# Post-norm attention and feed-forward layer on eight cores: loads, Haar evictions and first projection blocks rearranged

## The chip, the cores and the metric

The kernel runs on the 8 cores of one Trainium2 chip. Each core takes 2048 of the 16,384 tokens and shares nothing with the others but the chip's memory. The metric is the device time in microseconds of the slowest core. A core has five engines, each with its own instruction stream: TensorE (PE, matrix products into the PSUM banks), VectorE (DVE), ScalarE (ACT), GpSimd (POOL) and SyncE (SP). SP, ACT and POOL also issue DMA transfers. Streams meet only at semaphores.

## What is computed

```python
def attn(query, W_qkv, b_qkv, W_out, b_out, weight_q, weight_v):
    qkv = query @ W_qkv.T + b_qkv
    q, v = qkv[..., :D], qkv[..., 2 * D:]        # per head: [B, H, L, Dh]
    cq, cv = _haar_wavedec(q, 3), _haar_wavedec(v, 3)
    prod = [cq[j] * weight_q[:, j] * (cv[j] * weight_v[:, j]) for j in range(3)]
    prod.append(cq[3] * cv[3])
    a = prod[0]
    for d in prod[1:]:
        a = _haar_idwt_step(a, d)
    return a @ W_out.T + b_out

def ffn(x, w_gate, w_up, w_down):                # integer weights times 1/127
    return (silu(x @ wg.T) * (x @ wu.T)) @ wd.T

x = _layernorm(x + attn(x, ...))                 # x: [2, 8192, 1024] f32
x = _layernorm(x + ffn(x, ...))                  # hidden width 3072
```

The Haar transform runs along the tokens and is linear, so the kernel applies it to x before the projection: a product of each x tile with a 128x128 Haar matrix.

## The kernel before, in words

A core's 2048 tokens are 16 x tiles of 128 tokens by 1024 channels, f32, 512 KB each. The q and v weights come as 16 slabs, for each of 8 chunks of 128 output channels one for q (side 0) and one for v (side 1).

At the start these steps run per x tile t:
- SP loads it (line 326, semaphore `s_x[t]`): tiles 0 to 7 at once, tiles 8 to 15 in pairs, each pair once the v slab of chunk 2, 3, 4 or 5 has landed.
- VectorE casts it to bf16 into one of four buffers (`cast`, line 1039, `s_cast`).
- TensorE multiplies it with the Haar matrix (`haar_mm`, line 474): 8 matmuls of 128 columns, in two halves k = 2t and 2t + 1, each into one of four banks (4 to 7), `s_hm`.
- ScalarE evicts both halves to `xh` (`haar_evict`, line 781, `s_hev`).

GpSimd loads the slabs with a cast to bf16 on the way (`slab_load`, lines 363 and 364): chunks 0 and 1 at once, chunks 2 to 7 after x tile 4 has landed. Then follow the loads of the output weights and the additions of the bias to the x tiles.

The projection goes in blocks (c, u): chunk c, group u of four token tiles (512 tokens), one side into each of two banks. Blocks 0 to 3 are (0, 0), (1, 0), (0, 1), (1, 1); from block 4 on chunks 2 to 7 follow, each with groups 0 and 1. Block b uses banks 0 and 1 if it is even, 2 and 3 if odd. Blocks 0 to 3 are partly done in halves of 256 columns (`proj_half`, line 508), the rest in 512 (`proj_part`, line 488). ScalarE scales the q side (`q_evict`, lines 798 to 804, `s_q`), VectorE multiplies it with the v side (`qv_product`, lines 1069 and 1071, `s_pv`) and later runs the inverse transform (`inverse`). Block b may open its banks when block b - 2 has been read. Between the early pieces TensorE multiplies a tile of ones into bank 3, which nothing reads (`keep_busy`, line 464): 12 matmuls before the first x tile and 5, 6, 5 and 5 later.

After block 15 come grouped products for the second half of the tokens (line 518), the output projection (line 556), the norm, and the feed-forward stage (lines 654 and 661). The order on each engine is the order in which the code is written.

Of the kernel before, what the change touches and what calls it, by code (L numbers as in the profile page):

```python
# [14 lines left out]
D = 1024  # L15
# [3 lines left out]
TG = 512  # L19
# [7 lines left out]
NT = 16  # L27
# [66 lines left out]
def _build_nc():  # L94
# [70 lines left out]
    ones = at16("t_ones", o_h + 65536, TG)  # L165
    assert o_t + 12544 + 2048 <= AB
# [157 lines left out]
    def sync_prog(e):  # L324
# [3 lines left out]
        for t in range(0, 8, 1):  # L328
            x_load(t)
# [31 lines left out]
    def pool_prog(e):  # L361
# [47 lines left out]
        slab_load(0)  # L409
# [7 lines left out]
        slab_load(1)  # L417
        e.wait_ge(s_x[4], 16)
# [42 lines left out]
    def tensor_prog(e):  # L461
        def keep_busy(n):
            for _ in range(n):
                e.matmul(pb[3], ones[:, 0:128], ones, start=True, stop=True, skip_group_check=True)

        def haar_mm(t):
            e.wait_ge(s_cast, t + 1)
            for i in range(2):
                k = 2 * t + i
                if k >= 4:  # L470
                    e.wait_ge(s_hev, k - 3)
                for kk in range(4):
                    f = 128 * (4 * i + kk)
                    mm = e.matmul(pb[4 + k % 4][:, 128 * kk:128 * (kk + 1)], xbft(t)[:, f:f + 128], haar,  # L474
# [22 lines left out]
        def proj_half(b, i, si):  # L497
            c, u = BLOCKS[b]
            cols = slice(256 * i, 256 * (i + 1))
            e.wait_ge(s_hev, 8 * u + 4 * (i + 1))  # L500
            e.wait_ge(s_slab[2 * c + si], 16)
            if b >= 2 and i == 0:
                if si == 0:
                    e.wait_ge(s_q, 4 * (b - 1))
                else:
                    e.wait_ge(s_pv, 2 * (b - 1))
            for kk in range(8):
                mm = e.matmul(pb[2 * (b % 2) + si][:, cols], slabt(c, si)[:, 128 * kk:128 * (kk + 1)],  # L508
                              xh[:, 0, kk, TG * u + 256 * i:TG * u + 256 * (i + 1)],
                              start=(kk == 0), stop=(kk == 7), skip_group_check=True)  # L510
            if i == 1:
# [1138 lines left out]
```

## Time and profile before

| what | us |
|---|---|
| runs before | 629.29, 630.0, 630.0; median 630.0 |
| profiled execution, its own time | 629.25 |
| span of its slowest core (core 2) | 627.7 |
| spans of the eight cores | 625.6 to 627.7 |
| TensorE busy | 614.6 (98% of the span) |
| VectorE busy | 502.3 (80%) |
| ScalarE busy | 298.8 (48%) |
| GpSimd busy | 86.0 (14%) |

The profile is of one execution. Starts are in us from the start of the core's span. A row of a timeline is a group of equal instructions with its start, its length, and in brackets the idle time before it and what ended that. Matmuls overlap, so the length of a single group is a little more than the distance to the next start.

### The profile page before, as it was taken

Reading aid. Unit: us, or ns where it says so; the run is one execution under the profiler, and the core shown is the slowest. Engines: PE = TensorE matmul, PEld = TensorE weight load, DVE = VectorE, ACT = ScalarE, POOL = GpSimd, SP = SyncE. Lnnn points to the kernel's source line nnn. Section 1 sums busy time; section 2 is a strip of 40 time slices with the busy share of each in tenths; the row PEclk is TensorE's granted clock in tenths of the full one; section 3 lists DMA queues with packets and bytes.
Section 4 is the critical chain, followed back from the end, with each engine's and each line's share of the span. In section 5 each row is a group of like instructions: output and inputs, shape, how many; then the busy total and the mean of one; then the engine's idle time right before and its main releaser. Section 6 shows DMA issues by size and latency. Waiting matters only on the chain.

```text
span 627.7 us, 10554 instructions; the slowest of 8 cores (625.6 to 627.7 us)
## 1 busy us (share of the span) xinstructions
PE 614.6 (98%) x2973; PEld 285.0 (45%) x2973; DVE 502.3 (80%) x799; ACT 298.8 (48%) x632; POOL 86.0 (14%) x131
## 2 busy tenths in 40 slices
PE   7899999999999999999999999999999999999995
PEld 3655544444444444444444444444444444444443
DVE  2368788777978899889989997888887887899854
ACT  2535547667875555554553111265455555511212
POOL 2651000400001111011001111321100100010101
PEclk8999999999999999999999999999999999999999
DMA  7999995592514942123107031413311321001211
GB/s 186 224 235 228 163 156 88 117 152 82 100 22 153 361 150 76 68 78 123 69 1 134 7 130 66 136 67 136 134 68 68 116 86 68 1 1 55 80 69 67
DMA packets 36009, 67.82 MB, mean 108 GB/s; under 512 B 19184, under 2 KB 20208, under 8 KB 35440
## 3 DMA queue, kind: packets, MB, share of 16 engines
q0 software_dynamic: 14016, 46.14, 29.4%
q1 hardware_dynamic: 21648, 20.98, 11.3%
q8 instruction: 25, 0.41, 0.3%
q14 instruction: 32, 0.26, 0.2%
q10 hardware_dynamic: 288, 0.03, 0.0%
HBM read 45.12 MB, written 8.39 MB: 85 GB/s over the span
## 4 chain that ended last, share of the span: by engine, by line
PE 94%; DMA 3%; DVE 0%; SPq 0%; issue 0%; ACT 0%; DVEq 0%; ACTq 0%
PE pb L654 46%; PE pb L661 23%; PE pb L556 9%; PE pb L518 8%; PE pb L488 7%; DMA t_xr<-xn 3%; PE pb L508 1%; PE pb L474 1%; SPq L326 0%; DVE t_xbf L1039 0%; ACT t_yb L980 0%; DVE t_bst L1142 0%; DVE t_yb L1268 0%; ACT t_rs L809 0%; DVE t_yb L1158 0%
## 5 line engine op out<-in xcount | busy, mean ns | idle before, releaser
L654 PE MATMUL pb<-t_x1T,t_w 128*128 128x512 bf16 x768 | 174.1, 379 | 0.1
L654 PEld LDWEIGHTS pb<-t_x1T,t_w 128*128 128x128 bf16 x768 | 75.0, 98 | 91.0 <-issue 1.5
L661 PE MATMUL pb<-t_wd,t_h 128*128 128x512 bf16 x384 | 85.5, 379 | 0.0
L947 ACT ACTIVATE t_sg<-pb 128x512 f32<-128x512 f32 x96 | 57.1, 595 | 29.5 <-DVE pb L1323 29.5
L654 PE MATMUL pb<-t_tx,t_w 128*128 128x512 bf16 x288 | 66.1, 379 | 0.3
L654 PE MATMUL pb<-t_x1n,t_w 128*128 128x512 bf16 x288 | 66.1, 379 | 0.0
L661 PE MATMUL pb<-t_tf,t_hs 128*128 128x512 bf16 (+1 forms) x300 | 65.1, 370 | 0.1
L661 PEld LDWEIGHTS pb<-t_wd,t_h 128*128 128x128 bf16 x384 | 37.6, 98 | 45.3
L556 PE MATMUL pb<-t_wo,t_mix 128*128 128x512 bf16 x256 | 56.6, 379 | 0.0
L389 POOL DMA_DIRECT2D t_w<-wgu x23 | 12.9, 559 | 275.0 <-PE pb L654 185.9
L488 PE MATMUL pb<-t_xh,t_slab 128*128 128x512 bf16 x208 | 46.0, 379 | 0.0
L661 PEld LDWEIGHTS pb<-t_tf,t_hs 128*128 128x128 bf16 x300 | 29.2, 98 | 33.7 <-issue 1.6
L654 PEld LDWEIGHTS pb<-t_tx,t_w 128*128 128x128 bf16 x288 | 27.7, 98 | 35.5 <-issue 3.4
L654 PEld LDWEIGHTS pb<-t_x1n,t_w 128*128 128x128 bf16 x288 | 28.1, 98 | 34.1 <-issue 0.6
L406 POOL TENSOR_TENSOR t_yb<-t_yb,t_x1n 128x512 f32<-128x512 f32 x16 | 20.7, 1291 | 162.5 <-ACT t_yb L966 162.5
L940 ACT ACTIVATE pb<-pb 128x512 f32<-128x512 f32 x48 | 27.9, 582 | 30.4 <-PE pb L654 30.4
L556 PEld LDWEIGHTS pb<-t_wo,t_mix 128*128 128x128 bf16 x256 | 25.1, 98 | 30.2
L1323 DVE TENSOR_TENSOR pb<-pb,t_pt 128x512 f32<-128x512 f32 x48 | 32.1, 695 | 5.3 <-PE pb L654 5.1
L1336 DVE TENSOR_TENSOR t_h<-pb,t_sg 128x512 bf16<-128x512 f32 x48 | 32.8, 682 | 0.4
L928 ACT ACTIVATE t_pt<-pb 128x512 f32<-128x512 f32 x48 | 28.9, 602 | 6.6 <-PE pb L654 4.3
L1323 DVE TENSOR_TENSOR pb<-pb,t_yb 128x512 f32<-128x512 f32 x48 | 31.3, 692 | 0.7 <-PE pb L654 0.7
L915 ACT ACTIVATE t_pt<-pb 128x512 f32<-128x512 f32 x24 | 14.3, 597 | 36.7 <-PE pb L654 25.4
(125 smaller groups left out, 844.6 us busy)
## 6 DMA issues: line engine op xcount, KB each, us to landing
t_w<-wgu POOLq DMA_DIRECT2D x23, 768.0 KB, 4.0
t_xr<-xn SPq DMA_DIRECT2D x16, 512.0 KB, 14.3
t_xr<-bout POOLq DMA_DIRECT2D x16, 512.0 KB, 47.3
y<-t_yb SPq DMA_DIRECT2D x15, 512.0 KB, 2.6
t_wd<-wd POOLq DMA_DIRECT2D x4, 1536.0 KB, 9.4
t_w<-wgu POOLq DMA_DIRECT2D x23, 256.0 KB, 2.9
t_slab<-wq POOLq DMA_DIRECT2D x8, 256.0 KB, 14.3
t_slab<-wv POOLq DMA_DIRECT2D x8, 256.0 KB, 17.3
```

The source lines that it names most:

```text
L406: e.tensor_tensor(out=out, in0=out, in1=x1n[:, D * t + TG * i:D * t + TG * (i + 1)], op=ALU.add).then_inc(s_dr, 1)
L488: mm = e.matmul(pb[2 * (b % 2) + si], slabt(c, si)[:, 128 * kk:128 * (kk + 1)], xh[:, u // 2, kk, TG * (u % 2):TG * (u % 2 + 1)], start=(k ...
L518: mm = e.matmul(pb[_grp_bank(c, bank)], w[:, 128 * kk:128 * (kk + 1)], x[:, kk, :], start=(name in ("M5", "N2") and kk == 0), stop=(kk == ...
L556: mm = e.matmul(pb[_wout_bank(t, n)], mix[:, kk * TOK + 128 * t:kk * TOK + 128 * (t + 1)], wo[:, D * kk + TG * n:D * kk + TG * (n + 1)], s ...
L654: mm = e.matmul(pb[bank], w[:, 128 * kk:128 * (kk + 1)], x[:, kk, :], start=(opens and kk == 0), stop=(kk == 3), skip_group_check=True)
L661: mm = e.matmul(out, left[:, c], right[:, c], start=(opens and c == 0), stop=(c == NK - 1), skip_group_check=True)
L915: e.activation(out=part(j, i), in_=pb[GU_A["gu"[i]]], func=AF.Copy, bias=0.0, scale=1.0).then_inc(s_p5, 1)
L928: e.activation(out=part(j, 2 + i), in_=pb[(GU_A, GU_B)[i % 2][u]], func=AF.Copy, bias=0.0, scale=1.0).then_inc(s_cp, 1)
L940: e.activation(out=pb[GU_D[u]], in_=pb[GU_C[u]], func=AF.Copy, bias=0.0, scale=-1.0).then_inc(s_z, 1)
L947: e.activation(out=sg[i], in_=pb[bank], func=AF.Silu, bias=0.0, scale=S_DEQ).then_inc(s_silu, 1)
L1323: e.tensor_tensor(out=bank, in0=bank, in1=part(j, 2 + 2 * (i // 2) + 1 - i % 2), op=ALU.subtract).then_inc(s_fin, 1)
L1336: e.tensor_tensor(out=h[:, hc * 1024 + gi * TG:hc * 1024 + (gi + 1) * TG], in0=up, in1=sg[i], op=ALU.mult).then_inc(s_h, 1)
```

## The change

- SP issues, in one queue: x tiles 0 and 1, slab q of chunk 0, tile 2, slab v of chunk 0, tile 3, slab q of chunk 1, tile 4, slab v of chunk 1, tiles 5, 6, 7. The four slabs arrive as f32 (4096 bytes a partition instead of 2048) in a staging tile, and VectorE casts them (`slab_cast`). GpSimd no longer loads them. Its other slabs wait for tile 5 instead of tile 4.
- For x tiles 0 to 7 each Haar product uses banks 4 and 5. ScalarE evicts the first half, VectorE the second (`haar_evict_v`, semaphore `s_hed`).
- Block 0 uses banks 2 and 3, block 1 banks 6 and 7, block 2 banks 0 and 1, block 3 banks 2 and 3. Blocks 0 to 3 are projected in pieces of one to three token tiles (`proj_tiles`).
- The fillers go to bank 1 and are 12, then 4, 4, 3, 3 and 4.
- ScalarE's `q_evict(1)` stands ahead of `haar_evict(5)`.

The diff, cut to its core (`xh` takes the evicted tiles; `_hev` gives the count of `s_hev` after tile t):

```diff
+def _blk_bank(b):
+    return (2, 6)[b] if b < 2 else 2 * (b % 2)
+
+
+def _hev(t):
+    return t + 1 if t < 8 else 8 + 2 * (t - 7)
+
+
+def _haar_bank(k):
+    return 4 + k % (2 if k < 16 else 4)
...
+    ws32 = at32("t_ws32", o_h + 65536 + 4096, 4 * D)
...
+        def slab32_load(i):
+            e.dma_start(out=slab32(i), in_=(wq_d, wv_d)[i % 2][i // 2]).then_inc(s_slab32[i], 16)
+
+        x_load(0)
+        x_load(1)
+        slab32_load(0)
+        x_load(2)
+        slab32_load(1)
+        x_load(3)
+        slab32_load(2)
+        x_load(4)
+        slab32_load(3)
+        for t in range(5, 8):
...
-        slab_load(0)
...
-        slab_load(1)
-        e.wait_ge(s_x[4], 16)
+        e.wait_ge(s_x[5], 16)
...
-                e.matmul(pb[3], ones[:, 0:128], ones, start=True, stop=True, skip_group_check=True)
+                e.matmul(pb[1], ones[:, 0:128], ones, start=True, stop=True, skip_group_check=True)
...
-                if k >= 4:
-                    e.wait_ge(s_hev, k - 3)
+                if 2 <= k < 18:
+                    if k % 2:
+                        e.wait_ge(s_hed, k // 2)
+                    else:
+                        e.wait_ge(s_hev, k // 2)
+                elif k >= 20:
+                    e.wait_ge(s_hev, 8 + k - 19)
                 for kk in range(4):
                     f = 128 * (4 * i + kk)
-                    mm = e.matmul(pb[4 + k % 4][:, 128 * kk:128 * (kk + 1)], xbft(t)[:, f:f + 128], haar,
+                    mm = e.matmul(pb[_haar_bank(k)][:, 128 * kk:128 * (kk + 1)], xbft(t)[:, f:f + 128], haar,
...
-            e.wait_ge(s_hev, 8 * (u + 1))
+            e.wait_ge(s_hev, _hev(4 * u + 3))
             e.wait_ge(s_slab[2 * c + si], 16)
-            if b >= 2:
-                if si == 0:
-                    e.wait_ge(s_q, 4 * (b - 1))
-                else:
-                    e.wait_ge(s_pv, 2 * (b - 1))
+            if si == 0:
+                e.wait_ge(s_q, 4 * (b - 1))
+            else:
+                e.wait_ge(s_pv, 2 * (b - 1))
             for kk in range(8):
-                mm = e.matmul(pb[2 * (b % 2) + si], slabt(c, si)[:, 128 * kk:128 * (kk + 1)],
+                mm = e.matmul(pb[_blk_bank(b) + si], slabt(c, si)[:, 128 * kk:128 * (kk + 1)],
...
-        def proj_half(b, i, si):
+        def proj_tiles(b, lo, hi, si):
             c, u = BLOCKS[b]
-            cols = slice(256 * i, 256 * (i + 1))
-            e.wait_ge(s_hev, 8 * u + 4 * (i + 1))
+            cols = slice(128 * lo, 128 * hi)
+            e.wait_ge(s_hev, _hev(4 * u + hi - 1))
+            e.wait_ge(s_hed, 4 * u + hi)
             e.wait_ge(s_slab[2 * c + si], 16)
-            if b >= 2 and i == 0:
+            if b == 3 and lo == 0:
                 if si == 0:
-                    e.wait_ge(s_q, 4 * (b - 1))
+                    e.wait_ge(s_q, 4)
                 else:
-                    e.wait_ge(s_pv, 2 * (b - 1))
+                    e.wait_ge(s_pv, 2)
             for kk in range(8):
-                mm = e.matmul(pb[2 * (b % 2) + si][:, cols], slabt(c, si)[:, 128 * kk:128 * (kk + 1)],
-                              xh[:, 0, kk, TG * u + 256 * i:TG * u + 256 * (i + 1)],
+                mm = e.matmul(pb[_blk_bank(b) + si][:, cols], slabt(c, si)[:, 128 * kk:128 * (kk + 1)],
+                              xh[:, 0, kk, TG * u + 128 * lo:TG * u + 128 * hi],
                               start=(kk == 0), stop=(kk == 7), skip_group_check=True)
-            if i == 1:
+            if hi == 4:
...
-        keep_busy(5)
+        keep_busy(4)
         haar_mm(1)
-        keep_busy(6)
-        proj_half(0, 0, 0)
+        keep_busy(4)
+        proj_tiles(0, 0, 2, 0)
+        keep_busy(3)
         haar_mm(2)
-        keep_busy(5)
-        proj_half(0, 0, 1)
+        keep_busy(3)
+        proj_tiles(0, 2, 3, 0)
+        proj_tiles(0, 0, 3, 1)
         haar_mm(3)
-        keep_busy(5)
-        proj_half(0, 1, 0)
-        proj_half(0, 1, 1)
+        keep_busy(4)
+        proj_tiles(0, 3, 4, 0)
+        proj_tiles(0, 3, 4, 1)
+        proj_tiles(1, 0, 2, 0)
         haar_mm(4)
-        proj_part(1, 0)
+        proj_tiles(1, 2, 4, 0)
+        proj_tiles(2, 0, 1, 0)
+        proj_tiles(1, 0, 2, 1)
         haar_mm(5)
-        proj_part(1, 1)
+        proj_tiles(1, 2, 4, 1)
+        proj_tiles(2, 0, 1, 1)
+        proj_tiles(3, 0, 1, 0)
+        proj_tiles(3, 0, 1, 1)
         haar_mm(6)
-        proj_half(2, 0, 0)
-        proj_half(2, 0, 1)
+        proj_tiles(2, 1, 2, 0)
+        proj_tiles(2, 1, 2, 1)
         haar_mm(7)
-        proj_half(3, 0, 0)
-        proj_half(3, 0, 1)
-        proj_half(2, 1, 0)
-        proj_half(2, 1, 1)
-        proj_half(3, 1, 0)
-        proj_half(3, 1, 1)
+        proj_tiles(3, 1, 2, 0)
+        proj_tiles(3, 1, 2, 1)
+        proj_tiles(2, 2, 4, 0)
+        proj_tiles(2, 2, 4, 1)
+        proj_tiles(3, 2, 4, 0)
+        proj_tiles(3, 2, 4, 1)
...
-            for i in range(2):
+            for i in range(1 if t < 8 else 2):
...
+        q_evict(1)
         haar_evict(5)
-        q_evict(1)
...
+        def slab_cast(i):
+            e.wait_ge(s_slab32[i], 16)
+            e.tensor_copy(slabt(i // 2, i % 2), slab32(i)).then_inc(s_slab[i], 16)
...
+        def haar_evict_v(t):
+            e.wait_ge(s_hm, 2 * t + 2)
+            e.tensor_copy(xh[:, 0, 4:8, 128 * t:128 * (t + 1)], _tiles(pb[5])).then_inc(s_hed, 1)
...
-        for t in range(4):
-            cast(t)
+        cast(0)
+        haar_evict_v(0)
+        cast(1)
+        haar_evict_v(1)
+        slab_cast(0)
         alphas()
+        cast(2)
+        haar_evict_v(2)
+        slab_cast(1)
+        cast(3)
+        haar_evict_v(3)
+        slab_cast(2)
         cast(4)
+        haar_evict_v(4)
+        slab_cast(3)
+        qv_product(0)
         cast(5)
-        qv_product(0)
+        haar_evict_v(5)
         cast(6)
+        qv_product(1)
+        haar_evict_v(6)
         cast(7)
-        qv_product(1)
+        haar_evict_v(7)
```

On TensorE, from the Haar product of x tile 6 to block 4, where the full-width products of chunk 2 begin. pb is a PSUM bank; a matmul into it reads `t_xh` and a slab, a Haar product reads `t_haar` and `t_xbf`. Before:

```order
L474 MATMUL pb4<-t_haar_90,t_xbf_61 128x128 x4
L474 MATMUL pb5<-t_haar_90,t_xbf_61 128x128 x4
L508 MATMUL pb0<-t_xh_63,t_slab_66 128x256 x8
L508 MATMUL pb1<-t_xh_63,t_slab_66 128x256 x8
L474 MATMUL pb6<-t_haar_90,t_xbf_61 128x128 x4
L474 MATMUL pb7<-t_haar_90,t_xbf_61 128x128 x4
L508 MATMUL pb2<-t_xh_63,t_slab_66 128x256 x8
L508 MATMUL pb3<-t_xh_63,t_slab_66 128x256 x8
L508 MATMUL pb0<-t_xh_63,t_slab_66 128x256 x8
L508 MATMUL pb1<-t_xh_63,t_slab_66 128x256 x8
L508 MATMUL pb2<-t_xh_63,t_slab_66 128x256 x8
L508 MATMUL pb3<-t_xh_63,t_slab_66 128x256 x8
```

Ahead of these rows stood the Haar product of tile 5 and the whole v side of block 1. After, in the same place:

```order
L507 MATMUL pb4<-t_haar_90,t_xbf_61 128x128 x4
L507 MATMUL pb5<-t_haar_90,t_xbf_61 128x128 x4
L541 MATMUL pb0<-t_xh_63,t_slab_66 128x128 x8
L541 MATMUL pb1<-t_xh_63,t_slab_66 128x128 x8
L507 MATMUL pb4<-t_haar_90,t_xbf_61 128x128 x4
L507 MATMUL pb5<-t_haar_90,t_xbf_61 128x128 x4
L541 MATMUL pb2<-t_xh_63,t_slab_66 128x128 x8
L541 MATMUL pb3<-t_xh_63,t_slab_66 128x128 x8
L541 MATMUL pb0<-t_xh_63,t_slab_66 128x256 x8
L541 MATMUL pb1<-t_xh_63,t_slab_66 128x256 x8
L541 MATMUL pb2<-t_xh_63,t_slab_66 128x256 x8
L541 MATMUL pb3<-t_xh_63,t_slab_66 128x256 x8
```

From tile 6's Haar product to block 4 the pieces of blocks 2 and 3 for the tiles 4 and 5 shrank from 256 to 128 columns: tile 4's part now stands ahead of the Haar product of tile 5 or right behind it.

On VectorE, from the cast of x tile 4 to the q*v product of block 2. `t_xbf` is a cast x tile, `t_slab` a cast slab, `t_p` a q*v product. Before:

```order
L1039 CAST t_xbf_61<-t_xr_57 128x1024 x2
L1069 SCALAR_TENSOR_TENSOR t_p_81<-pb1,t_bv_55,t_q_80 128x4x16
L1071 TENSOR_TENSOR t_p_81<-pb1,t_q_80 128x4x112
L1039 CAST t_xbf_61<-t_xr_57 128x1024 x2
L1069 SCALAR_TENSOR_TENSOR t_p_81<-pb3,t_bv_55,t_q_80 128x4x16
L1071 TENSOR_TENSOR t_p_81<-pb3,t_q_80 128x4x112
```

After:

```order
L1084 CAST t_xbf_61<-t_xr_57 128x1024
L1088 CAST t_xh_63<-pb5 128x4x128
L1078 CAST t_slab_66<-t_ws32_92 128x1024
L1118 SCALAR_TENSOR_TENSOR t_p_81<-pb3,t_bv_55,t_q_80 128x4x16
L1120 TENSOR_TENSOR t_p_81<-pb3,t_q_80 128x4x112
L1084 CAST t_xbf_61<-t_xr_57 128x1024
L1088 CAST t_xh_63<-pb5 128x4x128
L1084 CAST t_xbf_61<-t_xr_57 128x1024
L1118 SCALAR_TENSOR_TENSOR t_p_81<-pb7,t_bv_55,t_q_80 128x4x16
L1120 TENSOR_TENSOR t_p_81<-pb7,t_q_80 128x4x112
L1088 CAST t_xh_63<-pb5 128x4x128
L1084 CAST t_xbf_61<-t_xr_57 128x1024
```

Each x cast now has an eviction of bank 5 behind it (tile 6's behind the product of block 1), and the last slab cast stands ahead of the first q*v product.

## Rows read from the trace of the kernel before

**Rows 1.** The page's chain that ended last, by engine, share of span

```profile
PE 94%; DMA 3%; DVE 0%; SPq 0%; issue 0%; ACT 0%; DVEq 0%; ACTq 0%
```

**Rows 2.** The chain in order of time, core 2: start, length (us), what

```profile
3.99 19.66 DMA t_xr<-xn
...
23.81 0.87 DVE t_xbf L1039
...
25.10 0.61 PE pb L474 x8
...
30.07 5.24 PE pb L508 x48
35.31 13.81 PE pb L488 x64
```

**Rows 3.** Timeline of TensorE on core 4, last pieces of the early blocks

```profile
29.45 5.40 PE L508 MATMUL pb<-t_xh,t_slab 128*128 128x256 bf16 x48
```

**Rows 4.** The same on core 5, from the Haar product of tile 5

```profile
22.58 0.61 PE L474 MATMUL pb<-t_haar,t_xbf 128*128 128x128 bf16 x8 [0.46 <-DVE t_xbf L1039]
...
27.52 5.40 PE L508 MATMUL pb<-t_xh,t_slab 128*128 128x256 bf16 x48
```

**Rows 5.** Span and mean granted TensorE clock of three cores

```profile
core 2: 627.7 us, clock 0.996
...
core 4: 627.6 us, clock 0.998
core 5: 625.6 us, clock 0.998
```

**Rows 6.** Timeline of TensorE on core 2, from tile 0 on

```profile
8.56 1.01 PE L474 MATMUL pb<-t_haar,t_xbf 128*128 128x128 bf16 x8 [2.39 <-DVE t_xbf L1039]
9.37 2.34 PE L464 MATMUL pb<-t_ones 128*128 128x512 bf16 x5
...
14.91 0.61 PE L474 MATMUL pb<-t_haar,t_xbf 128*128 128x128 bf16 x8 [0.15 <-issue]
15.36 1.24 PE L464 MATMUL pb<-t_ones 128*128 128x512 bf16 x5
16.74 1.03 PE L508 MATMUL pb<-t_xh,t_slab 128*128 128x256 bf16 x8
```

**Rows 7.** The page's DMA issues: count, KB each, median us to landing

```profile
t_xr<-xn SPq DMA_DIRECT2D x16, 512.0 KB, 14.3
...
t_slab<-wq POOLq DMA_DIRECT2D x8, 256.0 KB, 14.3
```

**Rows 8.** Timeline of VectorE on core 2: casts, q*v product, subtraction in PSUM

```profile
7.72 0.69 DVE L1039 CAST t_xbf<-t_xr 128x1024 bf16<-128x1024 f32 x1 [2.61 <-DMA t_xr<-xn]
...
20.62 0.69 DVE L1039 CAST t_xbf<-t_xr 128x1024 bf16<-128x1024 f32 x1 [1.95 <-DMA t_xr<-xn]
...
24.78 0.61 DVE L1071 TENSOR_TENSOR t_p<-pb,t_q 128x448 bf16<-128x448 f32 x1
...
46.52 0.69 DVE L1039 CAST t_xbf<-t_xr 128x1024 bf16<-128x1024 f32 x1
47.12 0.28 DVE L1069 SCALAR_TENSOR_TENSOR t_p<-pb,t_bv,t_q 128x64 bf16<-128x64 f32 x1
...
47.85 0.68 DVE L1039 CAST t_xbf<-t_xr 128x1024 bf16<-128x1024 f32 x1
...
82.30 0.70 DVE L1111 TENSOR_TENSOR pb<-pb,t_p 128x512 f32<-128x512 f32 x1 [0.98 <-PE pb L518]
```

**Rows 9.** Stretches of core 2: busy by engine, PEclk, DMA share, GB/s

```profile
3.00:7.00 4.00, 3.17 (x10) 1.05 (x8) 0.79 (x5) 1.49 (x2) 1.59 (x5) 1.00 0.85 205
8.00:20.00 12.00, 10.46 (x69) 5.80 (x69) 3.00 (x9) 4.34 (x8) 0.00 (x0) 0.86 1.00 233
20.00:23.00 3.00, 2.87 (x29) 2.36 (x29) 0.69 (x1) 1.74 (x6) 2.01 (x4) 1.00 0.99 345
8.00:10.00 2.00, 1.44 (x10) 1.13 (x11) 0.42 (x1) 0.76 (x2) 0.00 (x0) 0.61 1.03 230
10.00:12.00 2.00, 2.00 (x11) 0.89 (x9) 0.69 (x1) 0.33 (x1) 0.00 (x0) 0.53 0.99 236
```

**Rows 10.** Timeline of ScalarE on core 2, evictions of tile 2

```profile
15.39 1.09 ACT L781 ACTIVATE t_xh<-pb 128x512 bf16<-128x512 f32 x2 [2.15 <-PE pb L474]
```

**Rows 11.** GpSimd's issues of slabs 4 and 5 (lines 363, 364)

```profile
L363 POOL DMA_DIRECT2D t_slab<-wq x1: 528/528/528, 21.0 to 21.0; - x1
...
DMA to landing us min/median/max: 7.0/7.0/7.0
...
DMA to landing us min/median/max: 8.4/8.4/8.4
```

**Rows 12.** Line 326, SP's issues of x tiles 8 and 9

```profile
L326 SPq DMA_DIRECT2D t_xr<-xn x2: 328/822/1315, 30.0 to 30.4; - x2
...
DMA to landing us min/median/max: 9.0/10.8/12.6
```

More of the change, by code:

```diff
@@ L246, in _build_nc @@
     s_cast = S("x_cast")
+    s_slab32 = [S(f"slab32_{i}") for i in range(4)]
     s_hm = S("haar_mm")
     s_hev = S("haar_evicted")
+    s_hed = S("haar_evicted_vector")
     s_slab = [S(f"slab{i}") for i in range(16)]
@@ L316, in slabt, with slab32 @@
         return slab[:, 1024 * (2 * c + si):1024 * (2 * c + si + 1)]
+    def slab32(i):
+        return ws32[:, D * i:D * (i + 1)]
     def q_buf(b):
@@ L326, in x_load @@
             e.dma_start(out=xrt(t), in_=xn_d[128 * t:128 * (t + 1), :]).then_inc(s_x[t], 16)
-        for t in range(0, 8, 1):
+        def slab32_load(i):
[10 more added lines that the diff above has]
+        for t in range(5, 8):
             x_load(t)
@@ L524, in group @@
             if c == 0:
-                e.wait_ge(s_hev, 2 * NT)
+                e.wait_ge(s_hev, _hev(NT - 1))
             elif c == 1:
@@ L781, in haar_evict @@
                 e.activation(out=xh[:, t // 8, 4 * i:4 * i + 4, 128 * (t % 8):128 * (t % 8 + 1)],
-                             in_=_tiles(pb[4 + k % 4]), func=AF.Copy, bias=0.0, scale=1.0).then_inc(s_hev, 1)
+                             in_=_tiles(pb[_haar_bank(k)]), func=AF.Copy, bias=0.0, scale=1.0).then_inc(s_hev, 1)
         def q_evict(b):
@@ L787, in q_evict @@
                 e.wait_ge(s_proj, 2 * b + 1)
-                src = _tiles(pb[2 * (b % 2)])
+                src = _tiles(pb[_blk_bank(b)])
             elif b % 2 == 0:
@@ L1057, in qv_product @@
                 e.wait_ge(s_proj, 2 * b + 2)
-                vsrc = _tiles(pb[2 * (b % 2) + 1])
+                vsrc = _tiles(pb[_blk_bank(b) + 1])
             elif b % 2 == 0:
@@ L1094, in x2_sum @@
         def x2_sum(i):
-            e.wait_ge(s_hev, 2 * (12 if i == 0 else NT))
+            e.wait_ge(s_hev, _hev(11 if i == 0 else NT - 1))
             if i >= 3:
```

## The prediction

> **What bounds the kernel now.** First the chain of work that ended last: 94% of it is TensorE and 3% is DMA [rows 1]. Read in order of time, the DMA piece lies at the start: 19.66 us of x loads, then the cast of x tile 5 at 23.81, its Haar product at 25.10, and from there TensorE's own pieces without a gap; the first full-width block (block 4) starts at 35.31 [rows 2]. I call what lies before that the head. Only there does the change act.
>
> Does a shorter head shorten the kernel? The cores answer it, for they have heads of different length. The last 48 matmuls of line 508 start at 29.45 on core 4 and at 27.52 on core 5 and take 5.24 us by the chain, so the heads end at 34.7 and 32.8; on core 2 at 35.3 [rows 2, 3, 4]. The spans are 627.6, 625.6 and 627.7 us [rows 5]. What is left is 592.9, 592.8 and 592.4 us: heads 2.5 us apart, rests 0.5 apart. A microsecond off the head is a microsecond off the span, as far as the transfers behind it keep ahead (below). The slowest core, 2, sets the time, so I sum on core 2. Its execution took 629.25 us, 1.55 more than the span; the median of the runs shown is 630.0.
>
> **Units.** I count TensorE's work in the head in strips, a strip being 8 matmuls of 128 columns. The head has 8 Haar products (one strip each) and four blocks of 2 sides x 4 token tiles, 40 strips in all. From haar_mm(5) on there are 23, which take 35.31 - 25.10 = 10.2 us, 0.444 us each [rows 2]; a Haar strip alone is 0.45 (14.91 to 15.36), so narrow matmuls cost no more per column [rows 6]. Useful work of the head is then 40 x 0.444 = 17.8 us of 35.3; the rest is fillers and waiting for x.
>
> **Part 1, the loads: when tile 5 lands.** Before, ten transfers must end up to tile 5: six x tiles by SP and four slabs by GpSimd. A tile is 512 KB; a slab is written as 256 KB [rows 7]. While the two queues share the engines, 233 GB/s are moved, and tiles come 3.2 us apart (casts at 20.62 and 23.81), that is 1.6 us for each transfer [rows 8, 9]. In 20:23, with the first slabs done and mostly x moving, it is 345 GB/s [rows 9]. After, tile 5 is still the tenth transfer, now all of 512 KB: the slabs' written bytes double. At 345 GB/s a transfer takes 0.524 MB / 345 GB/s = 1.52 us. Tile 0 was cast at 7.72; nine transfers on it is 7.72 + 13.7 = 21.4 for tile 5, where before it was 23.81: 2.4 us earlier. The bounds: before, the nine took 23.81 - 7.72 = 16.1 us, 1.5 more than nine times 1.62, lost at the start; if that loss stays and the engines have a price per transfer, the gain is 0; at best the loads outrun TensorE (rival 2). The start is the weak point: 3:7 moved only 205 GB/s with x alone [rows 9]; I take most of it to lie before tile 0's late landing, which I keep. Nearest to the new state is the row 20:23 (one queue, all eight cores at work), so I take 2.4.
>
> A rule speaks against this gain: the Trainium skill, "DMA: Bandwidth & Descriptors", section "Issuing engines are not separate DMA queues", says that transfers of all issuers run on the same 16 DMA engines and interleave, and that where they are issued only saves issue time. By it tile 5, the tenth transfer in both kernels, would land when it did. The rows show a pair of queues at full DMA share and a lone one at full share with more bytes, so they don't decide it; it is rival 1.
>
> **Part 2, TensorE's order from tile 5 on.** Before, 23 strips follow the cast of tile 5, and 35.31 - 23.81 = 11.5 us pass [rows 2]. After, more of blocks 0 to 2 is done earlier, and I count 20 strips: haar 5 with 5 of projection, haar 6 with 2, haar 7 with 2, and then 8. Cast to Haar product takes about 0.95 us (core 5: cast to the product at 22.58 with TensorE idle; core 2 shows 1.29) [rows 2, 4]. 0.95 + 20 x 0.444 = 9.8.
>
> **Part 3, VectorE's new duties.** It gains four slab casts and eight evictions. A cast of 128x1024 from f32 occupies 0.60 (46.52 to 47.12) [rows 8]. The eviction of a 128x512 bank by VectorE is not in the trace; below it is the product of 448 columns out of PSUM, 0.61, above it the f32 subtraction of 512, 0.70 [rows 8]; I take 0.6, the start-to-start price. Two transfers take 3.0 us and carry cast + eviction + slab cast = 1.8, so VectorE hides up to tile 5. Behind it the order binds: cast 5 (start 0), Haar product 5 from 0.95 to 1.4, eviction 5 to 2.0, cast 6 to 2.6, the q*v product of block 1 (0.28 and 0.61 long, 0.73 together) to 3.4, then eviction 6, which waits for Haar product 6. TensorE gets there after 0.95 + 6 x 0.444 = 3.6 and ends it at 4.05; eviction 6 ends at 4.65, cast 7 at 5.25, and Haar product 7 starts at 5.3 instead of 4.95. This stall of 0.35 is new: tile 7's cast stands behind an eviction, though tile 7 landed at about 3.0. Head end: 9.8 + 0.35 + 0.1 for the many narrow pieces = 10.3 behind the cast of tile 5, against 11.5: 1.2 us gained. Each haar_mm now also waits for both evictions of the tile before, since there are two Haar banks for four; between two products stand at least 2 strips (0.9 us), and an eviction takes 0.6 and starts 0.1 after the product: 0.2 to spare at the narrowest, so nothing. ScalarE loses eight evictions (two take 1.09 [rows 10]) and is not the bound.
>
> **Part 4, is TensorE free when tile 5 comes?** Fillers cost 1.24 / 5, about 0.22 each [rows 6] (starts 15.36 to the next piece at 16.74 for five). From haar 1 to haar 2 TensorE has 3 strips and 7 fillers, 2.85 us; haar 2 to 3: 5 strips and 3 fillers, 2.87; haar 3 to 4: 5 and 4, 3.1; haar 4 to 5: 6 strips, 2.7. The loads give 2 x 1.52 = 3.04. TensorE is as fast as the loads with almost nothing over, and each late landing of a single DMA engine is handed on. I charge 0.3 us for that.
>
> **Part 5, what follows.** GpSimd's slab loads 4 to 15 now wait for tile 5 instead of tile 4: issued about 21.8 instead of 20.99. Slab 4 landed 7.0 us and slab 5 8.4 us behind their issue with two x tiles beside them [rows 11]; now at 28.8 and 30.7 at the latest, while block 4, at 21.4 + 10.3 + 0.3 = 32.0, needs the one and at 33.8, four strips on, the other: 3 us of cover each. SP's later x loads are chained to slabs 5, 7, 9 and 11, so they move by the same 0.8 or less. Tiles 8 and 9 landed 9.0 and 12.6 us behind their issue at 29.99 and 30.4 [rows 12], at 39.0 and 43.0; now at 39.8 and 43.8 at the latest. Their casts, at 46.52 and 47.85 [rows 8], move to 43.2 and 44.5. Tile 9 has the thinnest cover, 0.7 us; if it is gone, VectorE waits in that cast, and behind it the q*v product on which TensorE's banks hang.
>
> Sum on core 2: 2.4 + 1.2 - 0.3 = 3.3 us. Its own execution: 629.25 - 3.3 = 625.95. The three other runs have a median 0.75 higher; I put a part of that on top and say 626.3.
>
> **Rivals.**
> 1. The engines have a price per transfer, not per byte (the rule above). Tile 5 stays at 23.8, and the gain is 1.2 - 0.3 = 0.9 to 1.2: 628.4. For it: 1.62 and 1.52 us per transfer lie close, and part of my 2.4 is the loss at the start, which may stay. Against: once only one queue has work, 345 GB/s [rows 9]. Chance 0.16.
> 2. Loads quicker than 1.5, so that TensorE binds from haar 0 (8.56 [rows 6]): 17.8 us of strips, 18 fillers (3.9) and the stall, 8.56 + 22.05 = 30.6 against 35.3, gain 4.7: 624.9. Chance 0.07.
> 3. Slower than before: the limit is bytes. If one queue moved only the 233 GB/s of 8:20, a transfer of 512 KB would take 2.25 us, tile 5 would be cast at 7.72 + 20.25 = 28.0, the head would end at 38.3 + 0.3, 3.3 us later: 632.9. It decides from (35.3 - 10.6 - 7.7) / 9 = 1.89 us per transfer, 277 GB/s. For it: 3:7 with x alone shows 205. Against: 345 in 20:23. Chance 0.08.
> 4. The clock. Core 2 sat idle 2.39 us before haar 0 [rows 6], and then the granted clock was 0.61 in 8:10 and 0.53 in 10:12 [rows 9], the level of 1.2 GHz in part; its strip took 1.01 instead of 0.61 and five fillers 2.34 instead of 1.24. Before, the wait for x hid it. After, TensorE has nothing over (part 4), and the 1.5 us would be handed on: gain 1.8, 627.8. It can fall on any core that waits long for tile 0. Chance 0.10.
> 5. The head is shorter and something behind it takes part of it back (slabs or tile 8, 9 late): about half, 628.0. The rests of 592.4 to 592.9 speak against it. Chance 0.05.
>
> **How the numbers follow.** Forecast as summed, 625.0 to 627.4: 0.54. A measurement of this kernel can tell about 0.2%, 1.26 us, from no change, so faster means under 628.7. Faster: 0.54 + 0.07 + 0.10, most of 5 (0.04) and half of 1 (0.08), 0.83; I take 0.81 for what is not listed. Same: the rest of 1 and 5, 0.11. Slower: 0.08. The range leaves out rival 3 and the lower end of rival 2 and reaches to the upper part of 1: 624.5 to 629.0.
>
> **What would show it.** Tile 5 cast at about 21.4 on a core whose tile 0 is cast at 7.7 (18.5 to 19.5 where it is 5.0); 345 GB/s from 8 to 20; Haar product 7 waiting some 0.3 us for VectorE; block 4 some 10.3 us behind the cast of tile 5; a rest of 592 to 593 us. Wrong would be: slower casts than 1.9 us per transfer, waits of TensorE for slab casts, or a longer rest.

## The result, and the profile after

| | before | after |
|---|---|---|
| median, us | 629.74 (17 runs) | 631.27 (17 runs) |
| ratio, with its 95% interval | | 1.0024 [1.0017, 1.0031] |
| head (start of block 4), mean of 8 cores | 33.90 | 35.03 |
| what is left of the span behind it | 592.6 to 593.3 | 592.6 to 593.7 |
| x tile 5 has landed, mean | 22.45 | 22.60 |
| cast of x tile 5, mean | 22.61 | 23.88 |
| cast of x tile 7, mean | 26.67 | 28.83 |

The change makes the kernel 0.24% slower; 626.3 us and a gain of 3.3 us were forecast. Executions in a slower state of the chip, which falls on either kernel (709.08 us is one of the 17 of before), are left out of every ratio in this document. The loss is in the head, the stretch up to block 4: it grew by 1.13 us on the mean of the cores, and the longest head went from 35.2 to 36.4. What lies behind it kept its length.

The head is read at the first recorded matmul of block 4. On two cores of each kernel that matmul has no record (0 and 6 of before, 2 and 4 of after), and the row starts one matmul, 0.22 us, late. Both means are high by 0.05, and their difference stands. On core 2 it matters: block 4 began there at 35.93 in after, not at 36.15 as the rows below have it.

The page's chain of after, shares of the span by engine (before: [rows 1]):

```profile
PE 95%; DMA 2%; DVE 1%; issue 1%; ACT 0%; SPq 0%; DVEq 0%; ACTq 0%
```

DMA lost a point, VectorE gained one. The page is that of the slowest core, 2 before and 5 after. Where the points went, the chain in order of time shows on core 2, on which the forecast was summed (start, length, what; [rows 2] is its answer of before):

```profile
7.50 15.93 DMA t_xr<-xn
...
23.52 0.42 DVE t_slab L1078
...
24.12 0.28 DVE t_p L1118
24.40 0.53 DVE t_p L1120
24.93 0.61 DVE t_xbf L1084
...
25.79 0.61 PE pb L507 x8
26.39 2.23 PE pb L541 x32
28.62 0.46 PE pb L507 x8
...
29.78 0.76 DVE t_xbf L1084
...
30.78 0.61 PE pb L507 x8
...
32.44 3.65 PE pb L541 x32
...
36.15 1.03 PE pb L520 x4
```

Before, the x load led straight to the cast of tile 5. Now tile 5 lands at 7.50 + 15.93 = 23.43, but a slab cast and the q*v product come between that and its cast at 24.85. Further on the chain passes through VectorE once more, for tile 7. The order in which VectorE got there, by its timeline on core 2:

```profile
20.70 0.69 DVE L1084 CAST t_xbf<-t_xr 128x1024 bf16<-128x1024 f32 x1
22.91 0.69 DVE L1088 CAST t_xh<-pb 128x512 bf16<-128x512 f32 x1 [1.53 <-PE pb L507]
23.52 0.68 DVE L1078 CAST t_slab<-t_ws 128x1024 bf16<-128x1024 f32 x1
24.12 0.28 DVE L1118 SCALAR_TENSOR_TENSOR t_p<-pb,t_bv,t_q 128x64 bf16<-128x64 f32 x1
24.32 0.61 DVE L1120 TENSOR_TENSOR t_p<-pb,t_q 128x448 bf16<-128x448 f32 x1
24.85 0.68 DVE L1084 CAST t_xbf<-t_xr 128x1024 bf16<-128x1024 f32 x1
...
29.17 0.69 DVE L1088 CAST t_xh<-pb 128x512 bf16<-128x512 f32 x1 [0.66 <-PE pb L507]
29.78 0.75 DVE L1084 CAST t_xbf<-t_xr 128x1024 bf16<-128x1024 f32 x1
```

VectorE cast tile 4 at 20.70 and then stood 1.53 us ahead of the eviction of tile 4, waiting for the Haar product (bracket of 22.91). Everything behind that wait, the slab cast, the product, the cast of tile 5, went out back to back from 22.91 to 24.85. The landing of tile 5 no longer decided when it was cast. The waits of core 2 from 5 to 37 us (us in total, times, longest):

```profile
DVE t_xh L1088 <- PE pb L507: 8.7, 8, 1.6
...
PE pb L507 <- DVE t_xbf L1084: 4.8, 4, 1.9
```

All eight evictions of VectorE waited, 8.7 us in all, and four of TensorE's Haar products waited for VectorE's casts. Of those 4.8 us, 3.6 belong to tiles 0 and 1, whose casts waited for the transfers; 0.40 (tile 5) and 0.82 (tile 7) are the new ones. The last, in TensorE's timeline on core 2:

```profile
30.78 0.61 PE L507 MATMUL pb<-t_haar,t_xbf 128*128 128x128 bf16 x8 [0.82 <-DVE t_xbf L1084]
```

The stretches of core 2 (columns as in [rows 9]):

```profile
8.00:20.00 12.00, 8.68 (x73) 5.29 (x74) 6.48 (x15) 2.39 (x4) 0.00 (x0) 1.00 0.97 327
20.00:23.00 3.00, 2.81 (x38) 2.47 (x37) 1.47 (x4) 1.46 (x5) 0.00 (x0) 1.00 0.97 333
```

The throughput that the forecast counted on came, 327 and 333 GB/s where 345 were assumed, and 233 before. Yet tile 5 landed no earlier on the mean: the added bytes are the wider slabs. What stayed nearly the same is the number of packets from 8 to 20 us, before first (core 2, packets, MB, GB/s):

```profile
DMA packets 1026, 2.79 MB, mean 233 GB/s; under 512 B 119, under 2 KB 119, under 8 KB 1026
```

and after:

```profile
DMA packets 1092, 3.92 MB, mean 327 GB/s; under 512 B 135, under 2 KB 135, under 8 KB 1092
```

40% more bytes, 6% more packets. The bytes counted here are those written: a slab that is cast on the way is read as f32 and written half as wide. What the chip's memory had to deliver did not change, by this line, which the pages of both kernels have:

```profile
HBM read 45.12 MB, written 8.39 MB: 85 GB/s over the span
```

### The profile page after: what moved, and what is told of

Its sections match the earlier page's. It is cut to its first block, busy times and chain, and to the rows that moved or that the text cites. A ratio compares the mean times of both kernels' runs of the same rounds, so it can differ in the third digit from the quotient of the medians.

```text
span 629.0 us, 10701 instructions; the slowest of 8 cores (627.0 to 629.0 us)
## 1 busy us (share of the span) xinstructions
PE 613.4 (98%) x3026; PEld 285.8 (45%) x3026; DVE 509.3 (81%) x811; ACT 295.1 (47%) x624; POOL 84.1 (13%) x127
## 3 DMA queue, kind: packets, MB, share of 16 engines
HBM read 45.12 MB, written 8.39 MB: 85 GB/s over the span
## 4 chain that ended last, share of the span: by engine, by line
PE 95%; DMA 2%; DVE 1%; issue 1%; ACT 0%; SPq 0%; DVEq 0%; ACTq 0%
PE pb L695 46%; PE pb L702 23%; PE pb L589 9%; PE pb L551 8%; PE pb L520 7%; DMA t_xr<-xn 2%; PE pb L541 2%; PE pb L507 1%; DVE t_xbf L1084 0%; PE pb L492 0%; ACT t_yb L1021 0%; DVE t_xh L1088 0%; SPq L344 0%; DVE t_bst L1191 0%; DVE t_yb L1317 0%
## 5 line engine op out<-in xcount | busy, mean ns | idle before, releaser
L520 PE MATMUL pb<-t_xh,t_slab 128*128 128x512 bf16 x192 | 42.3, 379 | 0.0
L1385 DVE TENSOR_TENSOR t_h<-pb,t_sg 128x512 bf16<-128x512 f32 x48 | 32.7, 680 | 0.4
```

The lines of the kernel that those rows point to most:

```text
L520: mm = e.matmul(pb[_blk_bank(b) + si], slabt(c, si)[:, 128 * kk:128 * (kk + 1)], xh[:, u // 2, kk, TG * (u % 2):TG * (u % 2 + 1)], start=( ...
L1385: e.tensor_tensor(out=h[:, hc * 1024 + gi * TG:hc * 1024 + (gi + 1) * TG], in0=up, in1=sg[i], op=ALU.mult).then_inc(s_h, 1)
```

## The experiments

Two theories of the 1.1 us. **V**: VectorE's stream is executed in order; the cast of the next tile stands behind an eviction that waits for TensorE, and TensorE then waits for that cast. **L**: the loads are at fault, f32 slabs in SP's one queue. The first four kernels tell them apart.

**e1**, after with all eight evictions back on ScalarE:

```diff
         cast(0)
-        haar_evict_v(0)
         cast(1)
...
-            for i in range(1 if t < 8 else 2):
+            for i in range(2):
```

> The changed kernel, with all Haar evictions on ScalarE again (two banks, loads and TensorE order as changed). Theory V (VectorE's single stream is what costs: an eviction waits for its Haar product and holds the next cast behind it): casts 5 and 7 come earlier, the heads of the eight cores (to the first matmul of block 4) are on average 0.8 us shorter than the changed kernel's 35.0, and the time falls by about 0.8 us. Theory L (the f32 slabs in the one queue are what costs): heads and time as in the changed kernel, within 0.2 us.

**e2**, after with another order on VectorE alone:

```diff
         cast(4)
-        haar_evict_v(4)
         slab_cast(3)
-        qv_product(0)
+        haar_evict_v(4)
         cast(5)
+        qv_product(0)
...
-        haar_evict_v(6)
         cast(7)
+        haar_evict_v(6)
```

> The changed kernel with three moves in VectorE's order: slab cast 3 ahead of eviction 4, cast 5 ahead of the q*v product of block 0, cast 7 ahead of eviction 6. Nothing is taken away. Theory V: the wait for Haar product 7's cast (0.83 us) goes and cast 5 comes some 0.8 us sooner; heads 1.3 us shorter on average, the time 1.3 us lower than the changed kernel's, about level with before. Theory L: no change.

**e3**, after with the loads of before (slabs by GpSimd, cast on the way):

```diff
-        x_load(0)
-        x_load(1)
-        slab32_load(0)
...
+        for t in range(0, 8, 1):
             x_load(t)
...
+        slab_load(0)
```

> The changed kernel with the loads as before (GpSimd loads the four slabs with the cast on the way, gate at x tile 4, no slab casts on VectorE); evictions, banks and TensorE order as changed. Theory V: VectorE is relieved of four casts; heads 0.9 us shorter than the changed kernel's on average (34.1), x tile 5 lands no later than in the changed kernel. Theory L: the whole loss comes back and the reordering's gain of 1.2 us shows, heads at 32.6, time 1 us below before.

**e4**, before with the loads and slab casts of the change and nothing else:

```diff
-        slab_load(0)
...
+        slab32_load(0)
+        x_load(2)
...
         cast(4)
+        slab_cast(3)
         cast(5)
```

> The kernel before with only the loads changed: x tiles 0 to 7 and four f32 slabs in SP's queue, VectorE casts the slabs, gate at x tile 5. Theory V: the DMA engines take the same time per packet, x tile 5 lands when it did, 21.5 to 23.6, and VectorE has room for the casts: the time stays within 0.4 us of before. Theory L: x tile 5 or the slabs come later and the time rises by 1.5 us or more. My forecast of 1.52 us per transfer would have x tile 5 2 us earlier and the time 1.5 to 2 us lower.

Measured, heads and casts as means of the eight cores of one profile each, times against the kernel before. The row of after has its time and ratio from the first table (before 629.74 there); e1 to e4 were measured together with the 629.2 of this one:

| kernel | head | cast 5 | cast 7 | median | ratio |
|---|---|---|---|---|---|
| before | 33.90 | 22.61 | 26.67 | 629.2 | |
| after | 35.03 | 23.88 | 28.83 | 631.27 | 1.0024 |
| e1 | 33.47 | 22.38 | 26.62 | 630.03 | 1.0009 [1.0000, 1.0019] |
| e2 | 33.65 | 22.91 | 27.12 | 629.65 | 1.0005 [0.9996, 1.0014] |
| e3 | 34.42 | 23.20 | 28.23 | 629.98 | 1.0009 [1.0000, 1.0019] |
| e4 | 33.28 | 22.03 | 24.84 | 629.79 | 1.0006 [0.9998, 1.0015] |

L falls: with the new loads alone (e4) the head is the shortest of these. V holds: freeing VectorE of the evictions gives back 1.6 us of head (e1; 0.8 was expected), and the mere order, with all its duties kept, gives back 1.4 (e2; 1.3 was expected). With the old loads the changed kernel still casts tile 7 1.6 us later than before, and gets back 0.6 of head, where V let expect 0.9 (e3): by V that is the four slab casts, which VectorE is then spared. VectorE's timeline of e2 on core 2:

```profile
23.94 0.69 DVE L1084 CAST t_xbf<-t_xr 128x1024 bf16<-128x1024 f32 x1 [0.50 <-DMA t_xr<-xn]
24.55 0.28 DVE L1118 SCALAR_TENSOR_TENSOR t_p<-pb,t_bv,t_q 128x64 bf16<-128x64 f32 x1
...
25.72 0.69 DVE L1088 CAST t_xh<-pb 128x512 bf16<-128x512 f32 x1 [0.36 <-PE pb L507]
26.33 0.68 DVE L1084 CAST t_xbf<-t_xr 128x1024 bf16<-128x1024 f32 x1
```

The cast of tile 5 again waits for the DMA, as in [rows 8]. None of the four beats before: e1 and e4 have heads 0.4 and 0.6 us shorter than before's and rests 0.8 and 1.0 longer (last section).

Next, why tile 5 lands no earlier. Both kernels need ten transfers up to tile 5, with the same number of packets and the same bytes read. Is the price one per packet (P) or per byte (B)?

**r5**, after with half of each f32 slab loaded (512 of 1024 columns, used twice):

```diff
-            e.dma_start(out=slab32(i), in_=(wq_d, wv_d)[i % 2][i // 2]).then_inc(s_slab32[i], 16)
+            e.dma_start(out=slab32(i)[:, 0:512], in_=(wq_d, wv_d)[i % 2][i // 2][:, 0:512]).then_inc(s_slab32[i], 16)
```

> The changed kernel, where each of the four f32 slabs is loaded only in its first 512 columns (the second half of its weights is a copy of the first): as many packets as before, 128 each, but 2 KB instead of 4 KB, 1 MB less in all. In the changed kernel x tile 5 lands 16.6 us behind tile 0, mean of the cores. Theory P (the engines take the same time per packet, whatever its size): 16.3 to 16.9 again. Theory B (bytes set the time): two transfers' worth less, about 13.3.

**r6**, after with two of the four slab transfers left out:

```diff
-        slab32_load(0)
...
-        slab32_load(2)
...
-            e.wait_ge(s_slab32[i], 16)
+            e.wait_ge(s_slab32[i | 1], 16)
```

> The changed kernel, where only two of the four f32 slabs are loaded, whole, and each is cast twice (the other two are left out): 1 MB less as well, but 256 packets fewer. Theory P: x tile 5 lands two transfers sooner, 16.6 - 3.2 = 13.4 us behind tile 0. Theory B: 13.3 as well; the pair of this run and the one with half slabs tells them apart.

From tile 0's landing to tile 5's it takes 16.6 us in after, 15.0 in r5 (six cores 15.2 to 17.1, two 11.0 and 12.0), and 13.0 in r6 (all eight 12.0 to 14.1). Both take 1 MB off the slabs' 2 MB; their pages count 44.07 MB read instead of 45.12. Taken off in packets it gives 3.6 us. Taken off in bytes per packet it gives 0.5 on the mean of six cores, and 4.6 and 5.7 on the other two. The packets from 8 to 20 us on core 2, r5:

```profile
DMA packets 1043, 2.85 MB, mean 237 GB/s; under 512 B 129, under 2 KB 129, under 8 KB 1043
```

r6:

```profile
DMA packets 1036, 3.72 MB, mean 310 GB/s; under 512 B 129, under 2 KB 129, under 8 KB 1036
```

and r5 on core 0, one of the two quick ones:

```profile
DMA packets 1331, 3.89 MB, mean 324 GB/s; under 512 B 172, under 2 KB 172, under 8 KB 1331
```

On core 2 four kernels move 233 to 327 GB/s, and always 1026 to 1092 packets in 12 us, 85 to 91 per us. The other cores of the four kernels lie at 1017 to 1094, all but these two of r5 with 1331 and 1336, 111 per us. So P is what 30 of the 32 cores say, and B is refuted for them; but a fixed price of a packet is not shown, for 2 KB rows can go faster. Why they did on two cores and not on the other six stays open. (The head of r6, 36.75, is longer since its slab casts wait for later slabs; it is no version to use.)

**r7**, before with ScalarE's two small loads issued behind the eviction of tile 1. It asks whether such small transfers at the start hold the x tiles back:

```diff
-        e.dma_start(out=wfeat, in_=wfeat_d).then_inc(s_wfeat, 16)
-        e.dma_start(out=bias, in_=biasp_d).then_inc(s_bias, 16)
...
+        haar_evict(0)
+        haar_evict(1)
+        e.dma_start(out=wfeat, in_=wfeat_d).then_inc(s_wfeat, 16)
+        e.dma_start(out=bias, in_=biasp_d).then_inc(s_bias, 16)
```

> The kernel before, with ScalarE's two small loads (24 KB and 8 KB in 256 short packets) issued behind the eviction of x tile 1 instead of at 1.1 us. Between the landings of tiles 0 and 1 lie 2.9 us (mean), twice the 1.6 of a transfer. Theory S (the short packets hold the engines up at the start): tile 1 and all behind it land 1 us or more sooner, the time falls by 0.5 to 1 us. Rival (the start is slow for another reason): landings of tiles 1 to 5 relative to tile 0 within 0.3 us of before, time within 0.3 us.

A fall of 0.5 to 1 us was expected or none; it was 633.87 us, ratio 1.0061 [1.0046, 1.0076]. Tile 1 landed 1.3 us earlier (7.77), tile 5 no earlier (22.54), and the two small loads themselves only at 19.3 and 22.4 instead of 6.4 and 9.2. The waits of core 2, 5 to 40 us:

```profile
ACT t_q L798 <- DVE t_bq L1052: 4.2, 1, 4.2
DVE t_bv L1049 <- DMA t_bias<-biasp: 3.2, 1, 3.2
```

The gain at tile 1 was a matter of the order among the transfers, not of their sum, and the small loads, issued at about 10 us, landed only behind the large ones.

Now a version that uses this: **r8**, the changed loads, evictions on ScalarE, casts early, and TensorE's narrow pieces moved up as far as their tiles allow. The four fillers behind the Haar product of tile 3 are gone, and `q_evict(1)` stands behind `haar_evict(5)` again.

```diff
         haar_mm(4)
-        proj_tiles(1, 2, 4, 0)
+        proj_tiles(0, 3, 4, 1)
+        proj_tiles(1, 3, 4, 0)
+        proj_tiles(1, 0, 4, 1)
         proj_tiles(2, 0, 1, 0)
...
         haar_mm(7)
+        proj_tiles(2, 2, 3, 1)
         proj_tiles(3, 1, 2, 0)
```

> A version meant to beat both: loads as changed, all Haar evictions on ScalarE, VectorE casts each x tile as soon as it lands (cast 5 and 7 ahead of the q*v products of blocks 0 and 1, slab cast 3 ahead of both), and TensorE's pieces moved up: block 1's and both v sides' pieces as soon as their slab is cast. Theory V: with casts 5 to 7 no longer late (cast 7 at about 26.5 or sooner) the heads average 32.2 to 32.7, 1.2 to 1.7 us shorter than before's 33.9, and the time falls by 0.5 to 1.5 us below before. Theory L: heads as in the changed kernel or longer, since the loads rule.

630.87 us, 1.0022 [1.0012, 1.0032]: slower than before, where 0.5 to 1.5 us less was expected. Block 4 did start at 32.4 (mean), 1.5 us earlier than before, but then TensorE's timeline on core 0 reads:

```profile
27.99 4.18 PE L537 MATMUL pb<-t_xh,t_slab 128*128 128x128 bf16 x72
32.01 1.67 PE L517 MATMUL pb<-t_xh,t_slab 128*128 128x512 bf16 x7
35.21 12.59 PE L517 MATMUL pb<-t_xh,t_slab 128*128 128x512 bf16 x57 [1.52 <-issue]
```

This is a stop ahead of the 8th matmul of block 4, where the program has no wait, on all eight cores, 0.7 to 2.1 us long. Shortly before it a 16 KB packet of a queue that the page calls instruction was under way. DMA of r8 on core 0, 32.7 to 33.2 us:

```profile
q0 software_dynamic: 36, 0.06, 86.0%
q8 instruction: 1, 0.02, 13.4%
```

On each core that packet begins 2.2 to 2.6 us before the stop ends. On core 4, the slowest of r8, more followed: about a microsecond behind its stop of 2.07 us the granted clock fell to 0.5 (the level of 1.2 GHz) for 3.4 us, and seven matmuls took 0.43 us each instead of 0.22, which is 1.5 us (columns as in [rows 9]):

```profile
38.00:39.00 1.00, 1.00 (x4) 0.40 (x3) 0.00 (x0) 0.00 (x0) 1.00 (x4) 0.50 0.93 193
...
41.00:44.00 3.00, 3.00 (x15) 1.37 (x14) 0.27 (x2) 1.14 (x4) 0.06 (x1) 1.00 1.04 265
```

Core 6 stood as long and kept its clock.

The guess on the stop: TensorE runs out of instructions, since narrow matmuls use them up faster (128 columns take 0.055 us, 512 take 0.22). Two kernels test it. They put eight fillers less, or more, ahead of the first Haar product, so that every later piece of work moves to another place in TensorE's stream of instructions:

```diff
-        keep_busy(12)
+        keep_busy(4)
```

> The kernel of r8 with 4 fillers instead of 12 ahead of the first Haar product; nothing else. In r8 block 4 starts at 32.4 us (mean of the cores), but on all eight cores TensorE stops for 0.7 to 2.1 us (mean 1.45) ahead of the 8th matmul of block 4, where the program has no wait. The trace has 16 KB packets of a queue named instruction, and the second of them inside the program starts 2.2 to 2.6 us before the end of the stop on each core. Theory F (TensorE waits for its own instructions): the stop belongs to a place in TensorE's instruction stream, so with 8 fillers fewer it moves 8 matmuls later, to the 16th matmul of block 4 (1.8 us later in time). If the fetch keeps its time it has then almost nothing left: stop 0 to 0.4, time 629.3 to 629.9. If the fetch itself is started by a place in the stream, it moves too, and the stop stays 1.0 to 1.5: time 630.3 to 631. Rival D (a slab, a bank or another engine is late): the stop stays at the 8th matmul of block 4 with the same length, time 630.9.

and

```diff
-        keep_busy(12)
+        keep_busy(20)
```

> The kernel of r8 with 20 fillers instead of 12 ahead of the first Haar product (all of them while TensorE waits for tile 0 or a little past it); nothing else. Theory F: the stop comes 8 matmuls earlier in the program, at the last matmul ahead of block 4, and is longer by up to 1.8 us if the fetch keeps its time, or as long as in r8 (1.4) if the fetch moves with the stream. Rival D: the stop stays at the 8th matmul of block 4.

TensorE's timeline of r10, core 0:

```profile
28.68 4.18 PE L537 MATMUL pb<-t_xh,t_slab 128*128 128x128 bf16 x72
35.66 13.76 PE L517 MATMUL pb<-t_xh,t_slab 128*128 128x512 bf16 x62 [2.80 <-issue]
```

The stop is now ahead of the first matmul of block 4 instead of the 8th, on seven of the eight cores, and up to 2.6 us long (the 2.80 of the row holds one matmul without a record). On those seven block 4 begins 2.4 to 2.9 us after the start of the 16 KB packet. The program does have a wait at this place, for ScalarE to read the q side of block 2, and on five cores the profile puts the stop down to it; but ScalarE had done that 0.8 to 3.0 us before the wait was executed (core 2: 32.21 and 34.05). r10 ran once, in 630.48 us. r9, cores 0 and 6:

```profile
35.02 10.97 PE L517 MATMUL pb<-t_xh,t_slab 128*128 128x512 bf16 x49 [0.17 <-issue]
```

```profile
31.43 13.76 PE L517 MATMUL pb<-t_xh,t_slab 128*128 128x512 bf16 x62
```

In r9 the stop is ahead of the 15th matmul and nearly gone: 0.17, 0.17 and 0.72 us on three cores, nothing that counts on five. It moved by seven matmuls each way where eight were expected, since the waits of the program stand in the same stream. Counted in matmuls, weight loads and waits, the stop comes behind exactly 699 instructions of TensorE in r8, in r9 and in r10, on every core that stops and whose records are whole: it belongs to a place in the stream of instructions. The rival (a late slab or bank) would have left it at its place in the work.

r9 ran in 628.36 us against 629.38, ratio 0.9983 [0.9973, 0.9994], faster than before; 629.3 to 629.9 was expected. On the mean of the cores its span is 2.3 us shorter than that of r8: 1.3 by the stop, 0.3 by an earlier block 4, 0.2 by the slow clock of core 4 in r8. The remaining 0.5 is not accounted for.

## Why the prediction was wrong, point by point

Summed on core 2, as the forecast was. By TensorE's rows the head of before ends at 35.15, where block 4 starts:

```profile
29.91 5.40 PE L508 MATMUL pb<-t_xh,t_slab 128*128 128x256 bf16 x48
35.15 5.13 PE L488 MATMUL pb<-t_xh,t_slab 128*128 128x512 bf16 x23
```

The forecast took 35.31 from the chain, which is 0.16 later; so its 23 strips took 0.437 us each and not 0.444. After, the head ends at 35.93, which is 0.78 later. Tile 5 landed 0.22 earlier (23.43 against 23.65), its cast came 1.42 behind its landing instead of 0.16, which costs 1.26, and from the cast to block 4 it took 11.08 us instead of 11.34, which gains 0.26.

- **What bounds the kernel, and that a microsecond of head is one of span:** held. 628.7 - 35.93 = 592.77, before 627.7 - 35.15 = 592.55.
- **Part 1, the loads, is the step that failed most.** It gave tile 5 2.4 us at 345 GB/s. The rate came, 327 and 333, and tile 5 landed no earlier (16.6 us behind tile 0 against 16.3, means). The rate had risen by written bytes alone, while both kernels need the same ten transfers up to tile 5, with the same packets and the same bytes read: rival 1, a price per transfer, came true, which had 0.16. The two bounds were right; the choice between them went by the row with the most bytes, while the row on packets in a stretch was not read. Rival 1 rested on the Trainium skill, "DMA: Bandwidth & Descriptors", section "Issuing engines are not separate DMA queues": transfers of all issuers share the same 16 engines, and where they are issued saves only issue time. The trace agrees, tile 5 at 22.60 with one issuer against 22.45 with two.
- **Part 3, VectorE, is the second.** The prices were right: an eviction is 0.69 long, 0.61 start to start, a slab cast 0.60. "VectorE hides up to tile 5" added up occupied time (1.8 us in 3.0) and left out that an engine which executes in order is also held by its waits. The eviction waits for the Haar product, 0.7 to 1.6 us each time, and the cast that the next product needs stands behind it. Tile 5 was cast 1.3 us behind its landing on the mean, where before it was 0.2. From cast 4 to cast 5 it took 4.15 us, where the loads as forecast gave 3.0: quicker loads alone would not have brought the gain.
- **The stall of Haar product 7** was forecast at 0.35 and was 0.82, with product 7 at 5.93 behind cast 5 instead of 5.3. Most of the difference is the step from a cast's start to its product, 1.00 (29.78 to 30.78), which the sum took as 0.65 there though it had used 0.95 for tile 5.
- **Part 2, TensorE's order,** held in its count: 20 strips in 35.93 - 25.79 = 10.14, which is 8.7 of strips, 0.82 of stall, and 0.6 for restarts behind stops and small gaps. Parts 2 and 3 together were to gain 1.2 behind the cast of tile 5 and gained 0.26.
- **Part 4** charged 0.3 for a backlog of TensorE. There was none: TensorE waited for VectorE at tile 5 (0.40).
- **Part 5,** the later slabs and tiles 8 and 9, was right that the rest would not change, but its landings went by an earlier tile 5. GpSimd issued slab 4 at 24.04 instead of 21.8, slab 5 landed at 33.38 ("30.7 at the latest"), and tiles 8 and 9 landed at 43.16 and 46.49 (39.8 and 43.8 "at the latest"). Their casts, at 47.30 and 48.63, still did not wait.
- **Rival 1's own size** was off, 628.4 for 631.27: it kept the gain of Parts 2 and 3 whole and did not ask what the new waits cost once the loads give nothing. Rival 2 did not occur, as tile 5 landed no earlier, nor did rival 4: from 5 us to the end of the head the granted clock of after was 1.00 on all eight cores. Rival 3 had the right sign for another reason, since tile 5 was not late.

## What to carry to other kernels

Charge an engine that executes in order with its waits, not only with its work: before a duty that waits for engine A is put on engine B, look whether A's next step stands behind it on B, and put the cast that feeds the next tile ahead of the eviction. When transfers are to be made quicker, count the packets in the stretch that matters, and ask whether the bytes that rise are read or only written. When wide matmuls are cut into narrow ones, look at what the chain calls issue: the instructions themselves have to be there in time.

## What the runs showed of the hardware

- **Packets.** 85 to 91 packets per us at nearly full DMA share, for rows of 2 KB and of 4 KB, with 233 to 327 GB/s, on 30 of 32 cores of four kernels. Two cores of r5 moved 111 per us (1331 and 1336 in 12 us).
- **TensorE's instructions arrive by DMA.** The page of after counts

```profile
q8 instruction: 26, 0.43, 0.3%
```

  packets of 16 KB each. With more narrow matmuls TensorE stopped for 0.4 to 2.6 us, until 2.2 to 2.9 us after the start of such a packet (r8, r10), each time behind 699 instructions. In after some 630 instructions stand ahead of block 4, so that place comes later, among the wide matmuls, and no core stops. r9, with eight fillers less, was 2.4 us below r8, each against its own runs of before. The Trainium skill, "Perfetto Trace Analysis", section "Per-instruction lifecycle: what the profiler-reported window actually captures", gives 64 bytes for an instruction: 26 packets are then 6,656 of them, and TensorE's 3,026 matmuls with their weight loads are 6,052, so this is TensorE's queue, by an estimate.
- **Two small loads** issued at about 10 us took until 19.3 and 22.4 to land behind queued x tiles (r7).
- **A stop can cost twice.** Behind a stop of 2.07 us the granted clock of one core fell to 0.5 for 3.4 us (r8, core 4), and of another with the same stop it did not (core 6).
- **An unsettled 0.7 us.** From the first gate-up product to the first down product it takes 146.35 us in before and 146.45 in after on nearly every core, but 147.0 to 147.2 on most cores of e1, e4, r8, r9 and r10 (up to 148.0 on single ones), from short gaps of TensorE (0.2 to 0.35 us) that the profile puts down to issue. e4 has the very TensorE program of before, so it isn't TensorE's order; that it comes from how the other engines' instructions arrive was not tested. It is most of why shorter heads in e1 and e4 gave nothing, and r9 would be worth some 0.7 us more without it, by that estimate.
